# Making and restacking queries and keys by tiles of 128 columns, through DRAM

## The edit

START keeps two Q tiles, two K tiles and two halves of V of batch 0. The other tiles, the rest of V and the transposes of batch 1 become jobs of the steps, two a step in the first eight. Each tile's four halves of query and key (128 rows each) are stored to a DRAM tensor as soon as its K tile is taken, and loaded back restacked by four transfers, on which only the four heads of that tile wait; heads are taken in the order of the tiles. Weights of Q and K are loaded in halves and split by tiles of 128 columns, and most of the loads at the start are issued by ScalarE instead of SyncE.

```diff
--- before.py
+++ after.py
@@ -55,13 +55,13 @@
 LAST_STEP = STEPS + 5
 MIX_STEPS = (27, 28, 31, 33)
 WO_STEP = 4
-START = ([("X", 0, m) for m in range(TT)] + [("Q", 0, m) for m in range(DT)] + [("K", 0, m) for m in range(DT)]
-         + [("V", 0, m, half) for m in range(TT) for half in range(2)] + [("X", 1, m) for m in range(TT)])
+START = ([("X", 0, m) for m in range(TT)] + [(w, 0, m) for m in range(2) for w in "QK"]
+         + [("V", 0, 0, half) for half in range(2)])
 
 
 def set_step(u, k):
 
-    return 3 + (3 * u + k) * 10 // (3 * DT) if u < DT else 12 + (2 * (u - DT) + k) * 15 // N_W1
+    return 5 + (3 * u + k) * 8 // (3 * DT) if u < DT else 12 + (2 * (u - DT) + k) * 15 // N_W1
 
 
 def first_set(u):
@@ -73,12 +73,18 @@
     return h if h < 12 else 12 + (h - 12) // CHUNK * 14 // 10
 
 
+def stack_step(m):
+
+    return max((m + 1) * HPT, 5 + m)
+
+
 def step_jobs():
     jobs = {s: [] for s in range(LAST_STEP)}
-    ahead = [("Q", 1, m) for m in range(DT)] + [("K", 1, m) for m in range(DT)]
-    ahead += [("V", 1, m, half) for m in range(TT) for half in range(2)]
-    for s, job in enumerate(ahead):
-        jobs[s].append(job)
+    ahead = [("V", 0, 1, half) for half in range(2)] + [(w, 0, m) for m in range(2, DT) for w in "QK"]
+    ahead += [("X", 1, m) for m in range(TT)] + [(w, 1, m) for m in range(2) for w in "QK"]
+    ahead += [("V", 1, m, half) for m in range(TT) for half in range(2)] + [(w, 1, m) for m in range(2, DT) for w in "QK"]
+    for n, job in enumerate(ahead):
+        jobs[n // 2 if n < 16 else n - 8].append(job)
     for m in range(TT):
         jobs[21].append(("A", 0, m))
         jobs[22 + m] += [("O", 0, m, half) for half in range(2)]
...
+    qkd = nc.dram_tensor("qk_split", (B, DT, 4, P, S), F16, kind="Internal").ap()
...
-    W_PARTS = [[slice(0, D // 2), slice(D // 2, D)]] + 2 * [[slice(0, D)]] + [[slice(t * P, (t + 1) * P) for t in range(DT)]]
-    split_after = lambda n, part=-1: sum(len(W_PARTS[k]) for k in range(n)) + part % len(W_PARTS[n]) + 1
-    SPLITS = split_after(3)
+    tile_columns = [slice(t * P, (t + 1) * P) for t in range(DT)]
+    SPLIT_ORDER = ([(n, c) for c in tile_columns[0:2] for n in range(2)] + [(2, slice(0, D))]
+                   + [(n, c) for c in tile_columns[2:] for n in range(2)] + [(3, c) for c in tile_columns])
+    split_after = lambda n, m=DT - 1: 1 + max(k for k, (w, c) in enumerate(SPLIT_ORDER) if w == n and c.start <= m * P)
+    SPLITS = len(SPLIT_ORDER)
...
-    q_lo, q_hi, k_hi, k_lo = (qk[:, n] for n in range(4))
-    STACKS = (slice(1, 3), slice(1, 4, 2), slice(0, 3, 2))
+    q_lo, k_hi, q_hi, k_lo = (qk[:, n] for n in range(4))
+    STACKS = ((1, (2, 4)), (2, (0, 2)))
+    split_rows = lambda b, m, first, end: (qkd[b, m].rearrange("a (j p) s -> p (a j) s", j=HPT))[:, first * HPT:end * HPT]
...
-            def stack(b, j):
-
+            def stack(b, m):
+
+                taken(sp, "K", b, m)
+                sp.dma_start(qkd[b, m].rearrange("a p s -> p a s"), qk[:, :, m]).then_inc(qk_stored[m], 16)
+                sp.wait_ge(qk_stored[m], (b + 1) * 16)
                 if b > 0:
-                    sp.wait_ge(s_full, j * HPT + HPT)
-                for r, parts in enumerate(STACKS):
-                    sp.dma_start(qk_st[HD * r:HD * r + HD, :, j], qk[HD * j:HD * j + HD, parts]).then_inc(stacked[j], 16)
-
-            load_x(0)
-            for n, w in enumerate((wqT, wkT, wvT)):
-                load_weights(n, w)
-            sp.dma_start(tap_f, taps).then_inc(taps_in, 16)
-            sp.dma_start(tap_d[:], dvec.rearrange("a h -> h a"), allow_slow_non_contiguous=True).then_inc(taps_in, 16)
-            load_x(1)
-            load_ctx(0)
-            load_weights(3, woT)
+                    sp.wait_ge(s_full, m * HPT + HPT)
+                for r, parts in STACKS:
+                    sp.dma_start(qk_st[HD * r:HD * r + HD, :, :, m].rearrange("p a j s -> p (a j) s"),
+                                 split_rows(b, m, *parts)).then_inc(stacked[m], 16)
+                for side, part in enumerate((2, 1)):
+                    sp.dma_start(qk_st[0:HD, side, :, m], split_rows(b, m, part, part + 1)).then_inc(stacked[m], 16)
+
+            sp.dma_start(x_sb[:, 0:TT], x[0].rearrange("(t p) d -> p t d", p=P)).then_inc(x_in[0], 16)
+            for n, w in enumerate((wqT, wkT)):
+                sp.dma_start(raw[n][:, :, 0:D // 2], w[:, 0:D // 2].rearrange("(t p) o -> p t o", p=P)).then_inc(w_in[n], 16)
             sp.wait_ge(taps_low, 1)
             sp.dma_start(tapd, tap_s).then_inc(taps_stored, 16)
             sp.wait_ge(taps_stored, 16)
             load_toep(0)
-            for u in range(DT - 1):
-                load_rows(u)
-            taken(sp, "K", 0, DT - 1)
-            for j in range(HPT):
-                stack(0, j)
-            for c in range(1, TOEPS):
-                load_toep(c)
+            stack(0, 0)
+            load_rows(0)
+            stack(0, 1)
+            load_toep(1)
             load_ctx(1)
-            load_rows(DT - 1)
+            load_toep(2)
+            load_rows(1)
             for s in range(STEPS):
                 for c in range(TOEPS, CHUNKS):
                     if conv_step((c - TOEPS + 1) * CHUNK - 1) + 1 == s:
                         load_toep(c)
-                if s == 9:
-                    taken(sp, "K", 1, DT - 1)
-                    stack(1, 0)
-                    stack(1, 1)
+                for m in range(DT):
+                    if ("K", 0, m) in AT_STEP[s]:
+                        stack(0, m)
+                    if s == stack_step(m):
+                        stack(1, m)
                 if s in (8, 12):
                     load_ctx(s // 4)
-                if s in (12, 16):
-                    stack(1, s // HPT - 1)
+                if s in (2, 5):
+                    load_rows(2 + s // 5)
...
-                j, t = divmod(h, HPT)
+                t, j = divmod(h, HPT)
                 if s >= 2:
                     pe.wait_ge(max_done, s - 1)
-                if t == 0:
-                    pe.wait_ge(stacked[j], (b + 1) * 3 * 16)
+                if j == 0:
+                    pe.wait_ge(stacked[t], (b + 1) * 4 * 16)
...
-                    if a == (1, 0):
-
-                        for j in range(HPT):
-                            act.wait_ge(stacked[j], 3 * 16)
+                    if a[0] == 1:
+
+                        act.wait_ge(qk_stored[a[1]], 16)
...
+            def weights_high(part):
+                n, c = SPLIT_ORDER[part]
+                act.wait_ge(late_in[n] if n < 2 and c.start >= D // 2 else w_in[n], 16)
+                nc.scalar.activation(w_hi[n][:, :, c], raw[n][:, :, c], ACT.Copy, scale=W_SCALE[n]).then_inc(w_hi_done, 1)
 
             act.dma_start(consts[:], shapes).then_inc(eye_in, 16)
+            act.dma_start(tap_f, taps).then_inc(taps_in, 16)
+            act.dma_start(tap_d[:], dvec.rearrange("a h -> h a"), allow_slow_non_contiguous=True).then_inc(taps_in, 16)
+            act.wait_ge(x_in[0], 16)
+            act.dma_start(raw[2], wvT.rearrange("(t p) o -> p t o", p=P)).then_inc(w_in[2], 16)
+            act.dma_start(x_sb[:, TT:2 * TT], x[1].rearrange("(t p) d -> p t d", p=P)).then_inc(x_in[1], 16)
+            for n, w in enumerate((wqT, wkT)):
+                act.dma_start(raw[n][:, :, D // 2:], w[:, D // 2:].rearrange("(t p) o -> p t o", p=P)).then_inc(late_in[n], 16)
+            act.dma_start(c_in[0][:].rearrange("p n c -> p (n c)"), ctxr[0]).then_inc(ctx_in[0], 16)
+            for dst, src in BIASES:
+                act.dma_start(dst, src).then_inc(bias_in, 16)
+            act.dma_start(raw[3], woT.rearrange("(t p) o -> p t o", p=P)).then_inc(w_in[3], 16)
             weights_high(0)
+            weights_high(1)
             for n, job in enumerate(START):
                 if job == ("Q", 0, 0):
                     nc.scalar.mul(bq_s[:], bq_raw, SCALE).then_inc(biases_scaled, 1)
-                    weights_high(1)
-                    for dst, src in BIASES:
-                        act.dma_start(dst, src).then_inc(bias_in, 16)
-                if job == ("K", 0, 1):
                     weights_high(2)
+                    weights_high(3)
+                if job == ("K", 0, 0):
+                    weights_high(4)
+                if job == ("Q", 0, 1):
+                    pairs_high(0)
                 if job == ("V", 0, 0, 0):
-                    normalise(1)
-                    pairs_high(0)
+                    weights_high(5)
+                    weights_high(6)
                 take(n)
+            normalise(1)
             nc.scalar.copy(eye_b[:], eye_f)
...
             weights_low(0)
             for n, job in enumerate(START):
+                if n == 1:
+                    weights_low(1)
                 if n == TT:
                     dve.wait_ge(biases_scaled, 1)
+                    weights_low(2)
+                    weights_low(3)
                 if job == ("Q", 0, 1):
```

(54 more changed lines are left out.)

## The computation

```python
x = x + attn(layernorm(x))        # q, k, v = x @ w.T + b; causal softmax(q k / sqrt(32)) v; @ o_w.T + o_b
x = x + xattn(ctx, ctx, layernorm(x), ssm_kernel, D, 8)    # 32 heads of 8: outer products, causal convolution, times q
x = x + ffn(layernorm(x))         # rounded gate_up (2 x 1408), silu(gate) * up, rounded down
```

## Where the time went without the edit

| | before |
|---|---|
| time, median of 3 | 259.92 us (259.66 to 261.16) |
| span of the profiled execution, slowest core | 259.7 us |
| spans of the 8 cores | 252.2 to 259.7 us |
| TensorE busy | 184.1 us (71%) |
| VectorE busy | 189.7 us (73%) |
| ScalarE busy | 143.7 us (55%) |
| GpSimd busy | 126.1 us (49%) |
| DMA moved | 30.89 MB |

### Its profile

How to read it: one execution, slowest core, us unless ns; L and a number is a source line. 1 busy time by engine, 2 the same in 40 slices (tenths; PEclk the granted TensorE clock), 3 DMA queues, 4 the chain that set the end, 5 groups by cost and what they waited for, 6 DMA issues and landing times. The chain is left out here.

```text
span 259.7 us, 4600 instructions; the slowest of 8 cores (252.2 to 259.7 us)
## 1 busy us (share of the span) xinstructions
PE 184.1 (71%) x1628; PEld 135.8 (52%) x1628; DVE 189.7 (73%) x449; ACT 143.7 (55%) x292; POOL 126.1 (49%) x150
## 2 busy tenths in 40 slices
PE   7589722989889997696889851613949415699683
PEld 2268612769878886595788740413524101445241
DVE  2647521386989975769695899996798999999712
ACT  1446520478767786666966761701266113778980
POOL 1136510294775474665826119690148556356520
PEclk9979985899999999689999995555897755799999
DMA  6997199954349779966700000002500000001011
GB/s 182 280 299 220 43 311 260 308 180 108 126 145 227 247 177 262 321 216 161 240 3 0 3 1 0 5 0 69 194 0 0 0 3 1 0 0 40 4 61 60
DMA packets 18672, 30.89 MB, mean 119 GB/s; under 512 B 1279, under 2 KB 9625, under 8 KB 18521
## 3 DMA queue, kind: packets, MB, share of 16 engines
q1 hardware_dynamic: 18217, 29.94, 39.2%
q10 hardware_dynamic: 432, 0.66, 1.2%
HBM read 26.30 MB, written 1.14 MB: 106 GB/s over the span
## 5 line engine op out<-in xcount | busy, mean ns | idle before, releaser
L724 ACT ACTIVATE prob<-masked,negmax 128x128 f32<-128x128 f32 x64 | 25.7, 449 | 25.5 <-DVE negmax L889 24.8
L557 PE MATMUL g_ps<-kv_s,toep 128*128 128x288 f16 (+3 forms) x128 | 30.0, 250 | 6.5 <-POOL kv_s L423 5.1
L423 POOL TENSOR_TENSOR kv_s<-kv_f,kv_s 128x576 f16<-128x576 f32 x16 | 20.5, 1280 | 29.1 <-ACT kv_s L739 29.1
L558 PE MATMUL g_ps<-kv_s,toep 128*128 128x288 f16 (+3 forms) x128 | 29.6, 250 | 0.0
L559 PE MATMUL g_ps<-kv_s,toep 128*128 128x288 f16 (+3 forms) x128 | 27.6, 249 | 0.0
L889 DVE CUSTOM_DVE_ANT_0 masked<-s_ps,mask_f 128x128 f32<-128x128 f32 x64 | 20.1, 351 | 9.6 <-PE s_ps L587 9.4
L430 POOL TENSOR_SCALAR w_rows<-w_rows,w_inv 128x512 f32<-128x512 f32 (+1 forms) x15 | 14.2, 944 | 23.7 <-DVE w_inv L926 23.7
L1190 PE MATMUL gate_ps<-wqkv,xiT 128*128 128x512 bf16 (+1 forms) x48 | 14.2, 427 | 12.2 <-DVE gate L1437 11.5
L502 PE MATMUL g_ps<-xT,wqkv 128*128 128x256 f16 x64 | 18.7, 292 | 4.4 <-DVE xT L796 3.7
L918 DVE TENSOR_REDUCE w_max<-w_rows 128x2 f32<-128x1024 f32 (+1 forms) x15 | 19.8, 1317 | 2.8 <-DMA w_rows<-in_w 2.8
L1092 POOL TENSOR_TENSOR up<-up,gate 128x512 f32<-128x512 f32 (+1 forms) x12 | 14.9, 1245 | 13.6 <-ACT gate L1303 13.6
(11 more groups left out here) (216 smaller groups left out, 597.9 us busy)
## 6 DMA issues: line engine op xcount, KB each, us to landing
toep<-taps_split SPq DMA_DIRECT2D x16, 512.0 KB, 5.7
w_rows<-in_w SPq DMA_DIRECT2D x11, 512.0 KB, 4.8
qk_st<-qk SPq DMA_DIRECT2D x24, 128.0 KB, 8.0
w_rows<-in_w SPq DMA_DIRECT2D x4, 704.0 KB, 9.3
c_in<-in_ctxr SPq DMA_DIRECT2D x4, 384.0 KB, 7.7
s_b<-w_scales SPq DMA_DIRECT2D x1, 1408.0 KB, 6.3
x_sb<-in_x SPq DMA_DIRECT2D x2, 512.0 KB, 8.8
y<-in_wqT SPq DMA_DIRECT2D x1, 1024.0 KB, 8.0
```

Source lines behind the costliest of these rows:

```text
L423: nc.gpsimd.tensor_tensor(low, kv_f[:].rearrange("p n c -> p (n c)"), high, ALU.subtract).then_inc(kv_low, 1)
L557: nc.tensor.matmul(dst, th[:, 0, cols], kv[:, 0, 0:(LT - d) * YW], start=d == 0, stop=False)
L558: nc.tensor.matmul(dst, th[:, 0, cols], kv[:, 1, 0:(LT - d) * YW], start=False, stop=False)
L724: ins = nc.scalar.activation(prob[s % 2][:, at:at + w], masked[s % 2][:, at:at + w], ACT.Exp, bias=negmax[:, s % 2, t:t + 1], scale=-1.0)
```

## On the chip

Change in run time: +8.1%.

| | before | after |
|---|---|---|
| time, median | 259.79 us (4 runs) | 282.93 us (4 runs) |
| ratio, 95% interval | | 1.0815 (1.0725 to 1.0906) |
| spans of the 8 cores, profiled execution | 252.2 to 259.7 us | 266.5 to 281.5 us |
| first scores, median of the cores | 41.2 us | 36.2 us |
| from first to last scores, median of the cores | 117.1 us | 140.7 us |

The account below looks back on a forecast made before the run. The prediction took the way to the first scores, not an engine, to bound the start, and TensorE to be in use in the steps: -10.5 + 7 = -3.5 us, from 259.9 to 256.5 us, range 251 to 263.5 us.

Parts of the forecast that it names:

- the twelve restacking issues bind the start: Start: SyncE issues twelve restacking transfers from 31.85 us, 11.31 us long; TensorE idles 9.67 us until first scores at 43.58 us.
- The first scores at 33 us, 10.5 us sooner: Start: with one store and four loads ahead of them, the first scores come near 33 us, 10.5 us sooner.
- the store issued at 21 us and landings of 7.4 and 8.0 us: Start: store issued at 21 us, landing up to 7.4 us, loads 8.0 us; five issues add 4.7 us, partly overlapped.
- The moved work, 8.9 us on TensorE, 7 us of it felt in the steps: Attention steps: eight jobs moved from the start add 8.9 us on TensorE, 7 us felt, as idle time hides a little.
- TensorE was the engine in use in the steps: Attention steps: TensorE is busy 9.30 of 10 us at full clock, so work moved there is paid nearly in full.
- hold up the convolution for some 6 us and end at 262.5 us: Step 2: SyncE waits out the second tile's round trip, late toep loads stop TensorE some 6 us; kernel ends near 262.5 us.

## Looking back

### Why the prediction was wrong

The prediction said 256.5 us (251 to 263.5 us), 3.5 us faster; the kernel takes 282.9 us, 23 us slower. The main cause, stated outright: SyncE issues every load of the steps in program order, and the change makes it wait eight times for the landing of a tile's store before it may issue the loads that read it. It stands 45 to 53 us in these waits, the weight rows come late, VectorE stands in front of them 9 to 17 us, and TensorE behind VectorE. With only that standing taken away, and all jobs and bytes kept, the kernel took 264.96 us instead of 282.93 us: 18 of the 23 us (16 of 21 us by the ratios). With the waits kept and the eight moved jobs put back into the start, it took 282.96 us, nothing less. With only such waits put into the kernel before, without the traffic, it took 272.91 us instead of 259.94 us.

Point by point:

- That the twelve restacking issues bind the start: right only in part. TensorE's idle time ahead of the first scores, 9.67 us on the core that had been read, was 3.2 to 9.7 us by core. The way through DRAM took as long from its first issue to the first scores as the twelve transfers (medians 10.2 and 10.0 us). The first scores came sooner, at 36.2 instead of 41.2 us on the median core, as the restacking began 5 us sooner with fewer tiles ahead of it.
- The first scores at 33 us, 10.5 us sooner: met on the core that had been read (33.0 us, from 43.6 us), and by luck. The prediction's own terms, the store issued at 21 us and landings of 7.4 and 8.0 us, come to 36.4 us before any issue is counted. On that core the store was issued at 23.0 us, the loads 6.4 us later, and the first scores followed 3.7 us behind, as the loads landed in about 2.5 us. On the median core the store was issued at 26.5 us only. The gain was 5 us there, and 6.8 us from the slowest core before (43.6 us) to the slowest core after (36.8 us).
- The moved work, 8.9 us on TensorE, 7 us of it felt in the steps: the work was sized nearly right and is paid in full. Without the standing TensorE is busy 104.6 us from first to last scores, 95.1 us before, so 9.5 us more, and idle for 22 us in both.
- The step that failed is the one behind it: that TensorE was the engine in use in the steps, so that only its moved work would count there. The steps became 23.5 us longer, not 7 us. TensorE was full because the loads came in time; who issued them, and behind what, was not asked. Its idle time rose from 22 to 31 us, and its clock fell with it: the granted clock from first to last scores is 0.90 on the median core with the standing and 0.96 without, and the same matmuls take 109.7 and 104.6 us. SyncE's wait for a landing was counted for the first tile, on the way to the first scores, and for the second, as something that would hold up the convolution for some 6 us and end at 262.5 us. Six more such waits lie within the steps, and it was mostly the weight rows that came too late; for the convolution matrices TensorE waited 0 to 3.7 us by core. SyncE's waiting was seen as a danger, its number and its victim were not.

Even without the standing the kernel would not have been faster, with 264.96 us against 259.94 us: the 5 us gained at the start are less than the 10 us that the steps grow, and by the trace those are the moved TensorE work. With the eight jobs put back into the start as well, it took 262.59 us. TensorE's busy time was then that of before (95.3 us), but the steps were still 4.5 us longer, in idle time. What that rest is made of was not separated: SyncE still waited 9.7 to 20.5 us and VectorE 1.9 to 7.0 us for weight rows, whose loads also begin later in the program, and the way through DRAM remained (packets under 2 KB rose from 9,625 to 22,201, and the convolution matrices landed in 6.8 to 9.8 us by core against 5.7 to 7.2 us).

That the wait itself can't be dropped follows from the data, which are read back from where they are being written; the Trainium skill, "DMA: Bandwidth & Descriptors", section "Two DMAs through the same engine are not ordered", says in general that the completion semaphore is the ordering there is, and that a common queue is no substitute. No run here tried it. What can be chosen is what the issuing engine does between store and loads, and that choice was worth 18 us.

### What to carry to other kernels

Where one engine issues all loads in program order, a wait in its program is a wait of everything behind it. Count such waits over the whole kernel, times the landing time; the product is the size of the danger and not the loss itself (here 45 to 53 us of standing cost 18 us, and part of it took the place of waits for free buffers, which fell from 54 to 57 us to 21 to 28 us). Issue a store that is to be read back early, other loads after it, and the dependent loads last. A busy engine says what limits a stretch only as long as its inputs come in time, so ask what feeds it before a change is priced by its time alone. Work taken out of a start with idle time in it brings less there than it costs in steps without: moving the eight jobs brought the first scores 4 us forward and made the steps 5 us longer.

### What the runs showed of the hardware

- A small store waited for the loads that the same engine had issued before it. The 80 KB of the taps landed in 5.2 to 6.4 us by core with the large loads of that time issued by ScalarE, and in 12.6 to 14.7 us with the same loads issued by SyncE just before it, while the DMA engines were full in both (on core 3 a share of 1.08 and 1.03 from 15 to 20 us of the execution). The Trainium skill, "DMA: Bandwidth & Descriptors", section "Issuing engines are not separate DMA queues", says that issuing on several engines only saves the issuing time; here the landing of the small transfer differed by 7 to 8 us, and the measurement decides.
- A load of 128 KB from DRAM to 32 partitions landed in 2.4 to 3.3 us by core in the changed kernel, where 128 KB within SBUF took 5.9 to 8.3 us in the kernel before. With SyncE not standing, and other transfers issued between store and loads, it took 4.9 to 6.2 us, so most of the short time was probably that of an emptier queue.
- TensorE's granted clock followed its idle time: from first to last scores it was 0.96 with 22 us idle and 0.90 with 31 us idle (medians of the cores), and the same matmuls kept it busy for 104.6 and 109.7 us.
- Stores of 512 bytes to DRAM, each waited for before the next, in the midst of the other loads: six groups of four kept SyncE standing for 42.2 to 51.1 us by core, 1.8 to 2.1 us a store in the mean and 6.5 to 8.3 us in the longest, though next to nothing was moved.
